# A fused attention and mixture-of-experts block: another order of the pipelined steps, with six activation-table changes per pair in place of eight

### Which function is being tuned?

```
h   = layernorm(x)
q,k,v = (h wq + bq)/4, ctx wk + bk, ctx wv + bv
a   = softmax(causal(q k^T)) v
x1  = x + tanh(g0) * (a wo + bo)
t   = layernorm(x1)
p   = softmax(t gate_w^T); keep the two largest per token
m   = sum over those two e:  p[e] * silu(t expert_w[e]^T + expert_b[e])
out = x1 + tanh(g1) * (m combine_w^T)
```

### What was edited?

The same operations are put into another order on every engine, and some move to a later step. The output projection, its residual and the second layernorm's statistics move from pair i-2 to pair i-3; the fourth exponential (`exps` 3) moves from pair i-1 to i-2; silu 3 and 4 and expert unit 5 move from pair i-3 to i-4; `values` moves from pair i to i-1; the final addition (`finish`) moves to pair i-5. The `STAGES` constant goes from 6 to 8, and the queue of loads and stores (SyncE) serves later pair numbers in the same step. Several banks are given to other users. On ScalarE the silus and exponentials are grouped so that six fetches are left in a step, each directly ahead of the exponential or silu that needs its table. The arithmetic is the same.

The constants:

```diff
@@ -160,24 +160,24 @@
         table = sb("table", [P, 12])
 
         banks = [ctx.enter_context(nc.psum_tensor(f"bank{i}", [P, 512], F32)) for i in range(8)]
-        STAGES = 6
+        STAGES = 8
         X_T = 3
         QUERIES = 3
         C_T = 3
         KEYS = 3
         VALUES = 4
-        O_PROJ = 3
+        O_PROJ = 4
         X2_T = 2
         LOGITS = 2
-        MIX_T = 4
+        MIX_T = 3
         COMB = 4
-        S_BANK = [1, 0, 2, 1, 1, 0, 1, 0]
-        T_BANK = [0, 1, 0, 1, 1, 0, 1, 2]
-        E_BANK = [5, 2, 6, 5, 2, 6, 5, 6]
+        S_BANK = [1, 2, 0, 1, 0, 2, 0, 1]
+        T_BANK = [2, 0, 0, 1, 0, 1, 0, 1]
+        E_BANK = [5, 6, 2, 6, 5, 2, 6, 5]
         O_BANK = [7, 7]
-        ROW_BANK = [3, 3]
+        ROW_BANK = [3, 4]
         EARLY_BANK = [0, 1, 2]
-        PREP_BANK = [5, 6, 7, 2]
+        PREP_BANK = [5, 6, 7, 3]
         N_PREP = 4
         LATE_STEP = 2
         MASK_PE = ()
```

The order on ScalarE, in full:

```diff
@@ -909,68 +919,64 @@
             def step(i, r):
                 p, on = stages(i)
                 if on[4]:
+                    silu(p[4], 3)
+                if on[3]:
+                    attention_hi(p[3])
+                if on[2]:
+                    fetch_exp(1)
+                    exps(p[2], 3)
+                    exps(p[2], 4)
+                if on[4]:
+                    fetch_silu(2)
+                    silu(p[4], 4)
                     silu(p[4], 5)
-                    fetch_exp(1)
-                if on[2]:
-                    exps(p[2], 4)
+                if on[0]:
+                    context_hi(p[0])
+                if on[4]:
+                    silu(p[4], 6)
+                if on[3]:
+                    norm_2(p[3])
+                if on[0]:
+                    norm_1(p[0])
+                if on[4]:
+                    silu(p[4], 7)
+                if on[0]:
+                    keys_out(p[0])
+                if on[3]:
+                    xn2_hi(p[3])
+                if on[2]:
+                    fetch_exp(3)
                     exps(p[2], 5)
-                if on[0]:
-                    context_hi(p[0])
+                if on[1]:
+                    rows_out(p[1], 0)
+                if on[3]:
+                    logits_out(p[3])
+                if on[0]:
+                    xn_hi(p[0])
+                if on[3]:
+                    router_exp(p[3])
                 if on[2]:
                     exps(p[2], 6)
                     exps(p[2], 7)
-                if on[4]:
-                    fetch_silu(2)
-                    silu(p[4], 6)
-                if on[0]:
-                    norm_1(p[0])
-                if on[3]:
-                    norm_2(p[3])
-                if on[4]:
-                    silu(p[4], 7)
-                    fetch_exp(3)
-                if on[0]:
-                    keys_out(p[0])
-                if on[3]:
-                    xn2_hi(p[3])
+                if on[3]:
+                    fetch_silu(4)
+                    silu(p[3], 0)
+                    silu(p[3], 1)
+                if on[0]:
+                    queries_out(p[0])
+                if on[1]:
+                    fetch_exp(5)
+                    exps(p[1], 0)
+                if on[4]:
+                    mixture_hi(p[4])
                 if on[1]:
                     values_out(p[1])
-                    rows_out(p[1], 0)
-                if on[3]:
-                    logits_out(p[3])
-                if on[0]:
-                    xn_hi(p[0])
-                if on[3]:
-                    router_exp(p[3])
-                    fetch_silu(4)
-                if on[4]:
-                    mixture_hi(p[4])
-                if on[3]:
-                    silu(p[3], 0)
-                if on[0]:
-                    queries_out(p[0])
-                if on[3]:
-                    silu(p[3], 1)
-                    fetch_exp(5)
-                if on[1]:
-                    exps(p[1], 0)
                     exps(p[1], 1)
+                    rows_out(p[1], 1)
+                    exps(p[1], 2)
                 if on[3]:
                     fetch_silu(6)
                     silu(p[3], 2)
-                if on[1]:
-                    rows_out(p[1], 1)
-                if on[2]:
-                    attention_hi(p[2])
-                if on[3]:
-                    silu(p[3], 3)
-                    fetch_exp(7)
-                if on[1]:
-                    exps(p[1], 2)
-                    exps(p[1], 3)
-                if on[3]:
-                    fetch_silu(8)
-                    silu(p[3], 4)
 
             prepare_early()
             for i in range(LATE_STEP):
```

More of the change, by code:

```diff
@@ L405, in step @@
                 half = halves(r)
-                if on[0]:
[L407 to L410, removed]
-                if on[2]:
-                    stack_maxima(p[2], 1, half[2])
-                if on[1]:
-                    stack_queries(p[1], half[1])
-                    stack_maxima(p[1], 0, half[1])
-                if on[0]:
-                    stack_keys(p[0], half[0])
-                if on[1]:
-                    load_residual(p[1])
+                if on[4]:
+                    load_residual(p[4])
+                if on[2]:
+                    load_x(p[2])
+                if on[4]:
+                    stack_maxima(p[4], 0, half[4])
+                if on[3]:
+                    stack_keys(p[3], half[3])
+                if on[4]:
+                    stack_maxima(p[4], 1, half[4])
+                if on[3]:
+                    stack_queries(p[3], half[3])
+                if on[7]:
+                    store(p[7])
+                if on[1]:
+                    load_context(p[1])
             step(0, 0)
@@ L639, in step @@
-                    scores_T(p[2], 7, half[2])
+                    turn((max_ready, p[1] - 1, 8, 8), (exp_ready, p[2] - 1, 8, 8), (exp_ready, p[2] - 1, 8, 6),
+                         (max_ready, p[1] - 1, 8, 4), (max_ready, p[1] - 1, 8, 1), (exp_ready, p[2] - 1, 8, 4))
+                    scores_T(p[2], 3, half[2])
+                    turn((exp_ready, p[1] - 1, 8, 3), (exp_ready, p[1] - 1, 8, 2), (max_ready, p[1] - 1, 8, 7),
+                         (exp_ready, p[2] - 1, 8, 7), (max_ready, p[1] - 1, 8, 5), (max_ready, p[1] - 1, 8, 3),
+                         (exp_ready, p[2] - 1, 8, 5))
@@ new lines, in step @@
+                    scores_T(p[2], 4, half[2])
+                if on[3]:
+                    turn((y_ready, p[4] - 1, 1, 1), (row_ready, p[1] - 1, 2, 2), (v_ready, p[1] - 1, 2, 2),
+                         (x1_ready, p[3] - 1, 1, 1))
+                    output_projection(p[3])
+                if on[4]:
+                    turn((acc_step, p[3] - 1, 16, 8), (exp_ready, p[1] - 1, 8, 1), (max_ready, p[1] - 1, 8, 6),
+                         (rsub_ready, p[3] - 1, 1, 1), (x2l_ready, p[3] - 1, 1, 1), (max_ready, p[1] - 1, 8, 2),
+                         (acc_step, p[4] - 1, 16, 12))
+                    expert_unit(p[4], 5)
@@ L640, in step @@
+                if on[1]:
+                    turn((x1_ready, p[3], 1, 1), (y_ready, p[4] - 1, 1, 1), (row_ready, p[1] - 1, 2, 2),
+                         (v_ready, p[1] - 1, 2, 2))
+                    values(p[1])
                 if on[4]:
@@ L666, in step @@
                     scores(p[1], 3, half[1])
+                if on[3]:
+                    turn((max_ready, p[1], 8, 2), (acc_step, p[4], 16, 12), (acc_step, p[3] - 1, 16, 8),
+                         (exp_ready, p[1] - 1, 8, 1), (max_ready, p[1] - 1, 8, 6), (rsub_ready, p[3] - 1, 1, 1),
+                         (x2l_ready, p[3] - 1, 1, 1))
+                    transpose_xn2(p[3])
+                if on[2]:
+                    turn((o_ready, p[2] - 1, 2, 2), (o_ready, p[2] - 1, 2, 1))
+                    times_v(p[2], 0)
@@ new lines, in step @@
+                if on[1]:
+                    turn((max_ready, p[1], 8, 3), (exp_ready, p[2], 8, 5), (exp_ready, p[1] - 1, 8, 3),
+                         (exp_ready, p[1] - 1, 8, 2), (max_ready, p[1] - 1, 8, 7), (exp_ready, p[2] - 1, 8, 7),
+                         (max_ready, p[1] - 1, 8, 5))
+                    scores(p[1], 4, half[1])
+                if on[2]:
+                    turn((max_ready, p[1], 8, 4), (max_ready, p[1], 8, 1), (exp_ready, p[2], 8, 4),
+                         (max_ready, p[1] - 1, 8, 8), (exp_ready, p[2] - 1, 8, 8), (exp_ready, p[2] - 1, 8, 6))
+                    scores_T(p[2], 5, half[2])
@@ new lines, in step @@
+                if on[1]:
+                    turn((k32_ready, p[0], 1, 1), (cTl_ready, p[0], 1, 1), (mTl_ready, p[4] - 1, 1, 1),
+                         (q32_ready, p[0] - 1, 1, 1), (xTl_ready, p[0] - 1, 1, 1), (row_ready, p[1] - 1, 2, 1))
+                    transpose_maxima(p[1], 0)
+                if on[3]:
+                    turn((x2l_ready, p[3], 1, 1), (max_ready, p[1], 8, 2), (acc_step, p[4], 16, 12),
```

(128 more changed lines are left out.)

156 lines of the change are left out of this document (36 added, 120 removed).

### What did one profiled run look like?

The page is one execution under the profiler, slowest core; times in us unless marked ns, Lnnn a source line. Parts: engine busy times, 40 slices in busy tenths (PEclk is TensorE's granted clock), DMA queues, the critical chain, the costliest instruction groups (busy, mean ns, idle before and its releaser), DMA issues.

```text
span 1065.1 us, 31485 instructions
## 1 busy us (share of the span) xinstructions
PE 994.8 (93%) x10558; PEld 822.7 (77%) x10558; DVE 854.8 (80%) x3539; ACT 887.9 (83%) x1647; POOL 577.7 (54%) x1029
## 2 busy tenths in 40 slices
PE   4486999999999999999999999999999999999976
PEld 3365888888888888888888888888888888888755
DVE  6565888888888888888888888888888888888864
ACT  2153988888899888888998888889988888898876
POOL 2355655665565556655655566556655665655310
PEclk9598999999999999999999999999999999999998
DMA  6556555453455654544565545345555444454000
GB/s 166 79 87 90 91 101 98 78 85 70 81 96 102 101 94 83 77 75 81 98 101 101 95 81 77 73 81 100 101 101 95 80 76 76 80 101 81 22 11 20
DMA packets 101552, 90.18 MB, mean 85 GB/s; under 512 B 15880, under 2 KB 101392, under 8 KB 101392
## 3 DMA queue, kind: packets, MB, share of 16 engines
q1 hardware_dynamic: 101392, 88.18, 47.5%
HBM read 28.89 MB, written 8.39 MB: 35 GB/s over the span
## 4 chain that ended last, share of the span: by engine, by line
PE 48%; ACT 34%; issue 9%; DVE 5%; DMA 2%; SPq 2%; POOL 1%; ACTq 0%; DVEq 0%; POOLq 0%
PE bank L510 20%; PE bank L452 9%; ACT L907 7%; ACT L904 6%; ACT eT_own L799 6%; PE bank L443 5%; ACT xn L792 4%; ACT bank L824 4%; PE bank L434 4%; PE bank L482 2%; PE bank L466 2%; PE bank L498 2%; PE bank L572 2%; DVE x2T_lo L989 2%; ACT k L869 2%
## 5 line engine op out<-in xcount | busy, mean ns | idle before, releaser
L1087 DVE CUSTOM_DVE_ANT_0 unused<-bank,cst 128x128 f32<-128x128 f32 x1024 | 228.2, 286 | 25.9 <-PE bank L466 25.0
L510 PE MATMUL bank<-ew_hi,x2T_hi 128*128 128x512 f32 x512 | 211.1, 412 | 3.5 <-DVE mix L1115 3.5
L510 PE MATMUL bank<-ew_lo,x2T_hi 128*128 128x512 f32 x512 | 202.6, 396 | 0.0
L510 PE MATMUL bank<-ew_hi,x2T_lo 128*128 128x512 f32 x512 | 202.6, 396 | 0.0
L1115 DVE SCALAR_TENSOR_TENSOR mix<-bank,w_tok,mix 128x256 f32<-128x256 f32 x448 | 186.5, 475 | 19.3 <-ACT bank L824 19.3
L907 ACT ACT_TABLE_LOAD x128 | 164.2, 1283 | 2.2
L904 ACT ACT_TABLE_LOAD x128 | 164.2, 1283 | 2.2
L824 ACT ACTIVATE bank<-bank 128x512 f32<-128x512 f32 x256 | 148.7, 582 | 1.7 <-PE bank L510 0.9
L1096 DVE RECIPROCAL inv_sum<-bank 128x256 f32<-128x256 f32 x64 | 111.1, 1736 | 8.2 <-PE bank L498 8.1
L510 PEld LDWEIGHTS bank<-ew_hi,x2T_lo 128*128 128x128 f32 x512 | 96.4, 188 | 23.2
L510 PEld LDWEIGHTS bank<-ew_hi,x2T_hi 128*128 128x128 f32 x512 | 96.7, 189 | 20.2 <-DVE mix L1115 5.1
(11 more groups left out here) (143 smaller groups left out, 2439.9 us busy)
## 6 DMA issues: line engine op xcount, KB each, us to landing
KS<-k_part SPq DMA_DIRECT2D x192, 128.0 KB, 4.5
QS<-q_part SPq DMA_DIRECT2D x192, 128.0 KB, 4.6
c_in<-in_ctx_dram SPq DMA_DIRECT2D x32, 256.0 KB, 5.4
x_in<-in_x_dram SPq DMA_DIRECT2D x32, 256.0 KB, 5.6
x_res<-in_x_dram SPq DMA_DIRECT2D x32, 256.0 KB, 5.3
out_dram<-y SPq DMA_DIRECT2D x32, 256.0 KB, 2.3
w_nat<-in_L_ffn_expert_w_dram SPq DMA_DIRECT2D x8, 256.0 KB, 5.3
QS<-max_row SPq DMA_DIRECT2D x128, 4.0 KB, 1.8
```

Of the source, the lines that this page charges most:

```text
L510: last = mm(bank[:, :], l, r, start=n == 0, stop=n == len(terms) - 1)
L1087: last = v.tensor_tensor_reduce(unused[:, u % 2, g, :], bank[:, g * P:(g + 1) * P], causal, -1.0, 3.4e38, ALU.add, ALU.min, accum_out=neg_ ...
```

### What were the times without the change?

| what | before |
|---|---|
| time, median of 3 runs | 1069.37 us (1068.48 to 1071.07) |
| the profiled execution, time / span | 1066.81 us / 1065.1 us |
| TensorE (PE) busy | 994.8 us, 93% of the span |
| ScalarE (ACT) busy | 887.9 us, 83% |
| VectorE (DVE) busy | 854.8 us, 80% |
| GpSimd (POOL) busy | 577.7 us, 54% |
| mean granted TensorE clock | 0.977 |
| ACT_TABLE_LOAD, 256 in all | 328.4 us, 1283 ns each |
| share of PE / ACT in the chain that ended last | 48% / 34% |

### What was expected?

The prediction took TensorE to bound the steady part: 1069.4 us less 12 us of steady gain, with the drain's terms cancelling, gave 1057 us, rounded to 1058 us for filling losses, range 1036 to 1082 us.

### Faster or slower?

The edit saved 2.3% of the run time.

The changed kernel takes 1045.41 us (median of 4 runs, 1042.79 to 1046.87) against 1069.11 us before (also of 4): the ratio is 0.9773, with a 95% interval of 0.9749 to 0.9796. It is 23.7 us faster.

What follows compares the result with a forecast made beforehand.

Steps and rivals of the forecast that it cites:

- TensorE sets the pace there: Steady part: TensorE idles only 4.0 us of 400, 0.3 us a pair, so it bounds the time.
- little of ScalarE's 95 us can reach the end: Steady part: two fetches fewer per pair free 3.0 us of ScalarE, 95 us over 32 pairs, mostly without shortening the kernel.
- 0.4 us x 29 steady pairs = 12 us: Steady part: gain per pair of 0.2 us visible wait and about as much hidden between overlapping matmuls, 12 us in all.
- its matmuls are the same ones: Steady part: TensorE runs the same matmuls in a new order, so it still sets the pace; 29.9 us busy a pair.
- The forecast's 13.2 us: Total of the longest repeated TensorE wait, router_logits for x2T_lo, in the kernel before.
- The two cancel: Drain: 4.5 us gained by fetches left out against about 5 us more to drain, so no net change.
- 4.5 us for fetches left out: Drain: perhaps three fetches left out count in the chain of the last pairs' single operations, a gain of 4.5 us.
- 5 us for the longer order: Drain: last pair's projection and layernorm join its router's step, expert 5 and silu 3 and 4 come later; 5 us lost.
- The fill was taken as 0: Start of the kernel: no gain counted; 1057 us was only rounded to 1058 us for what filling may lose.
- The way to the slower side: Each step: projection-to-transpose_xn2 chain 0.7 us too long, 22 us lost, about 1091 us; chance of slower by over 0.3%: 0.25.

### Why was the prediction right in its direction and half the size?

The main cause of the measured 23.7 us is where a few instructions stand, not how many table changes there are. With three things of the old kernel moved as the change has them (one fetch of the Exp table behind the copies of keys and of the second layernorm's transpose, the context transposes to the head of TensorE's step, the output's store behind the stacking of the queries) and all eight table changes per pair kept, it took 1051.5 us against 1068.6 us: 17.2 us. Taking every table change out of the old kernel, with its order unchanged, gave only 7.4 us (1060.7 against 1068.1 us).

- **"TensorE sets the pace there", and "little of ScalarE's 95 us can reach the end": right.** The changed kernel without any table change, with ScalarE busy for 225.4 us in place of 330.7 of 400 in the steady part, took 1046.1 us against 1045.4 us. What of ScalarE did count was a place: one load of 1.28 us ahead of the copies that the router waits for cost the changed kernel 19 us (1064.75 us) with the number of changes the same. The Trainium skill, page "ScalarE: Activation LUTs", section "Rules for kernel authors", advises to group functions by table, and where the latency budget is tight to count about 2.7 us for each switch. In this trace the load and its fetch take 1.283 + 0.203 = 1.49 us, and the measurement decides.
- **"0.4 us x 29 steady pairs = 12 us": this step failed, by size.** The 28 steady steps gave 0.66 us each, 18.5 us. The forecast counted 0.2 us of TensorE's visible idle time (0.3 us per pair) and as much again, a guess, for hidden waits, and held TensorE's own work to be fixed because "its matmuls are the same ones". Both halves were short. In the steady part (130 to 970 us) the router's wait for the low part of the transposed second layernorm (`x2T_lo`) came to 8.5 us in 25 steps, 0.3 us per step; it was to be only partly removed and went whole. The forecast's 13.2 us for it hold three longer waits outside the steady part. And equal matmuls in another order do not take equal time: the first two `times_v` units and the context transposes take 2.61 us where the transposes stand between the units and 2.32 us where they stand ahead, and this 0.29 us per step shows as no idle time at all. With the fetch moved alone the old kernel's median step was 30.15 us, against 30.47; with the context transposes and the store moved too it was 29.85 us, and 0.29 of these last 0.31 us are the cheaper crossings between kinds of matmul. Over the 28 steps the fetch's place gave 4.2 us, the other two moves 10.9 us, and the last 3.4 us were not isolated. The Trainium skill, page "Perfetto Trace Analysis", section "Identifying the Most-Contended Engine", says that TensorE's matmul busy share is not a good measure of how close a kernel is to roofline, the most that the engine could do. The trace agrees: before, TensorE was busy 396.0 of 400 us, and the median step still fell from 30.47 to 29.66 us.
- **What the forecast did not see: SyncE's queue.** In the old kernel a pair's first scores started 0.28 us (median) after the last of its queries had landed, in the changed kernel 0.84 us. With the context transposes moved alone, nothing was gained (1067.86 us): the scores began 0.09 us after the landing in almost every step. Three limits lay within a few tenths of a microsecond of each other: the copy behind the fetch, the landing of the queries, and TensorE's own sequence. The fetch moved alone gained 5 us, the transposes alone nothing, and the two with the store 17.2 us, because one limit removed uncovers the next.
- **"The two cancel" in the drain: right, within 1.7 us.** From the start of the expert unit 7 that ends the 28 steps to the end it was 83.6 us before and 81.9 us after. The terms, 4.5 us for fetches left out and 5 us for the longer order, were near too, as far as single executions show: all table changes left out shortened the old kernel's drain to 79.2 us, by 4.4, and with none in either kernel the new order's drain is 82.7 us, 3.5 longer.
- **The fill was taken as 0 and gave 3.8 us, which is not explained.** TensorE's wait there for stacked row maxima fell from 6.3 to 3.9 us, but its wait for the stacked queries rose from 6.1 to 10.2 us. The granted clock, too, differs from execution to execution (50 to 100 us: 0.86 before, 0.84 in the changed kernel, 0.74 in the changed kernel without table changes, whose fill took 131.2 us in place of 124.7). Executions of the changed kernel lie 4 us apart, so the 3.8 us may be chance.
- **The way to the slower side did not come true.** The chain from the output projection to the second layernorm's transpose, now inside one step, was feared to be 0.7 us too long. It has nine units of TensorE to cover it, where the forecast counted seven, and TensorE waits for nothing of it among the steady steps. The room ahead of it is small: 3.0 us of ScalarE put ahead of the attention's copy, which the projection needs, cost 117 us (1162.2 us).

About 6 us between the three moves (1051.5 us) and the change (1045.4 us) were not isolated. In the two profiled executions, which are 9.3 us apart, 4.7 us lie in the fill, 3.4 us in the steady steps and 1.2 us in the drain. Whether eight table changes at other places would cost the new order anything was not run.

### What carries over to other kernels?

When several engines run within a few tenths of a microsecond of each other, idle time on the busiest one need not bound what an order can win (here 0.3 us of idle time per step, 0.66 us won), and a move that gains nothing alone may be half of one that gains: look for the wait that took its place. Before counting table loads, look at what stands behind each one in ScalarE's queue; before blaming an engine, look at what stands ahead of an urgent transfer in the queue that issues it.

### What did the runs show of the hardware that had not been expected?

Crossings between kinds of matmul on TensorE have a price that no idle column shows. From start to start in the steady part, medians in us (worked out from the starts in the traces of the old and the changed kernel with every table change left out): a 512-column expert matmul to the next 0.23, to the bf16 scores 0.24; bf16 scores to the next 0.055, to an expert matmul 0.028, to `times_v` (fp32) 0.149; a `times_v` to a transpose or to scores 0.20; a transpose to the next 0.109, to `times_v` 0.203; `router_logits` to a transpose 0.31, to `times_v` 0.17. The old order's `times_v` 0, transposes, `times_v` 1 takes 0.29 us per step more than the same three with the transposes ahead (2.61 and 2.32 us).

A repeated wait can cost more than its length. In the changed kernel with two more fetches per step (1162.2 us), TensorE waits 2.4 us ahead of the output projection, and the median step grew by 4.1 us, 29.66 to 33.76. Stretches and matmuls of that run behind one such wait:

```profile
core 0: us, PE busy (x) PEld busy (x) DVE busy (x) ACT busy (x) POOL busy (x), PEclk, DMA share, GB/s
...
631.00:633.00 2.00, 2.00 (x8) 1.60 (x6) 1.52 (x4) 1.97 (x4) 0.00 (x0) 0.52 0.73 232
...
635.00:640.00 5.00, 5.00 (x39) 4.27 (x38) 4.47 (x28) 3.44 (x7) 2.42 (x3) 1.00 0.18 54
```

```profile
start us, us, engine line op out<-in xcount [idle before <-releaser]
...
629.65 0.47 PE L454 MATMUL bank<-w_hi,oT_hi 128*128 128x256 f32 x2 [2.38 <-DVE oT_lo L1129]
...
632.14 0.63 PE L512 MATMUL bank<-ew_hi,x2T_lo 128*128 128x512 f32 x1
632.57 0.63 PE L512 MATMUL bank<-ew_hi,x2T_hi 128*128 128x512 f32 x1
```

After 2.38 us of idling the granted clock is 0.52 in the stretch from 631 to 633 us, about the lower of its two levels (1.2 of 2.4 GHz), and the expert matmuls start 0.43 us apart there, against 0.23 at 1.00. In the kernel before, whose repeated waits were 0.6 us at most, the granted clock from 450 to 850 us is 1.00.
